# Cross-attention with top-p experts on one core: the first expert's weights loaded before column block three (the fourth), its split in place during the weighted sums, half units weighted in twos, and another TensorE order

**Profiler page.** One profiled execution on the slowest core, in us unless ns is written; L12 is line 12 of the kernel. 1 busy time (PEld: TensorE's weight loads), 2 busy tenths in 40 slices (PEclk: granted clock), 3 DMA queues, 4 the chain that ended last, 5 costly groups with the idle time before them and its releaser, 6 DMA issues.

```text
span 225.0 us, 3306 instructions
## 1 busy us (share of the span) xinstructions
PE 210.2 (93%) x1187; PEld 168.3 (75%) x1187; DVE 133.4 (59%) x309; ACT 88.9 (40%) x185; POOL 4.8 (2%) x14
## 2 busy tenths in 40 slices
PE   7899999999959999679979999999999999999992
PEld 7753736557336768579868899898998998989991
DVE  2723332355378556622658868687777777785543
ACT  2120514213434353253245454636454554535221
POOL 7100000000000000000000000000000000000000
PEclk9999999999997999967999999999999999999998
DMA  6998999999999993000001625061060000000002
GB/s 225 415 420 292 310 410 362 396 397 419 416 408 409 418 415 125 0 0 4 0 0 31 252 52 227 3 224 57 15 267 0 0 0 1 3 0 0 0 0 85
DMA packets 9159, 39.70 MB, mean 176 GB/s; under 512 B 1144, under 2 KB 1592, under 8 KB 9144
## 3 DMA queue, kind: packets, MB, share of 16 engines
q1 hardware_dynamic: 8892, 39.27, 45.4%
q10 hardware_dynamic: 252, 0.23, 0.3%
HBM read 39.03 MB, written 0.46 MB: 176 GB/s over the span
## 4 chain that ended last, share of the span: by engine, by line
PE 51%; DVE 1%; issue 1%; ACT 1%; DVEq 0%
PE scores L846 26%; PE ptb L882 17%; PE ob L846 7%; PE tail L887 1%; DVE rows L771 0%; ACT hhi L433 0%; DVE rows L696 0%; DVE rows L687 0%; DVE hlo L702 0%; PE scores L778 0%; DVE xnT L766 0%; ACT rows L444 0%; DVEq L64 0%; PE mb L778 0%; DVEq L694 0%
## 5 line engine op out<-in xcount | busy, mean ns | idle before, releaser
L846 PE MATMUL scores<-x2hi,whi 128*128 128x448 f32 (+1 forms) x116 | 41.1, 354 | 0.5 <-issue 0.5
L433 ACT CAST hhi<-rows 128x448 fp32r<-128x448 f32 (+1 forms) x37 | 19.0, 516 | 52.6 <-DVE rows L696 50.6
L846 PE MATMUL scores<-x2lo,whi 128*128 128x448 f32 (+1 forms) x116 | 39.8, 343 | 0.0
L846 PE MATMUL scores<-x2hi,wlo 128*128 128x448 f32 (+1 forms) x116 | 39.8, 343 | 0.0
L702 DVE TENSOR_TENSOR hlo<-rows,hhi 128x448 fp32r<-128x448 f32 (+1 forms) x37 | 20.7, 561 | 18.9 <-ACT hhi L433 18.9
L882 PE MATMUL ptb<-hhi,whi 128*128 128x448 f32 (+1 forms) x74 | 25.8, 348 | 5.2 <-DVE hlo L702 5.2
L612 DVE TENSOR_TENSOR wlo<-ring,whi 128x768 fp32r<-128x768 f32 x28 | 26.8, 957 | 5.0 <-ACT whi L360 3.2
L882 PE MATMUL ptb<-hhi,wlo 128*128 128x448 f32 (+1 forms) x74 | 25.5, 344 | 0.0
L882 PE MATMUL ptb<-hlo,whi 128*128 128x448 f32 (+1 forms) x74 | 25.3, 342 | 0.0
L846 PEld LDWEIGHTS scores<-x2hi,whi 128*128 128x128 f32 x116 | 22.5, 194 | 3.3 <-issue 1.9
L917 PE MATMUL ob<-rows,probsT 125*64 125x256 f32 x192 | 23.4, 402 | 0.0
(11 more groups left out here) (158 smaller groups left out, 262.7 us busy)
## 6 DMA issues: line engine op xcount, KB each, us to landing
rows<-ctx_n SPq DMA_DIRECT2D x24, 512.0 KB, 14.9
ring<-wffn SPq DMA_DIRECT2D x14, 768.0 KB, 6.5
ring<-ctx_t SPq DMA_DIRECT2D x8, 1000.0 KB, 9.4
ring<-ctx_t SPq DMA_DIRECT2D x8, 500.0 KB, 6.6
first<-wffn SPq DMA_DIRECT2D x2, 768.0 KB, 12.0
wp<-wproj SPq DMA_DIRECT2D x1, 768.0 KB, 5.3
x<-xp SPq DMA_DIRECT2D x1, 512.0 KB, 3.6
wp<-wproj SPq DMA_DIRECT2D x1, 256.0 KB, 7.5
```

Of the source, the lines that this page charges most:

```text
L433: act.copy(hhi[s % 2][:, t], hid[s % 2][:, t]).then_inc(hhi_done, 1)
L846: ins = mm(dst, w[k], xx[:, k, t], start=n == 0, stop=n == 3 * KD - 1)
```

**Starting point.**

| quantity | value |
|---|---|
| time, median of 3 runs | 227.48 us (227.26 to 227.55) |
| the profiled execution's own time | 226.78 us |
| its span | 225.0 us |
| PE busy | 210.2 us (93%) |
| DVE busy | 133.4 us (59%) |
| ACT busy | 88.9 us (40%) |
| TensorE clock granted, mean | 0.974 |
| data moved | 39.70 MB, mean 176 GB/s |

**Computes.**

```python
def reference(x, ctx, mask, wq, wk, wv, wo, router_w, gate_w, up_w, down_w):
    # x (8,56,256), ctx (8,1500,256); wq..wo (256,256)
    # router_w (8,256), gate_w and up_w (8,512,256), down_w (8,256,512); float32
    h = layernorm(x)
    q, k_new, v_new = h @ wq.T, h @ wk.T, h @ wv.T
    k, v = concat([ctx, k_new], 1), concat([ctx, v_new], 1)
    attn = softmax(q @ k.T / 16)
    x = x + (attn @ v) @ wo.T
    h = layernorm(x).reshape(448, 256)
    w = top_p_weights(softmax(h @ router_w.T), 0.9)      # (448, 8)
    for e in range(8):
        y = (silu(h @ gate_w[e].T) * (h @ up_w[e].T)) @ down_w[e].T
        out = out + y * w[:, e:e+1]
    return x + out
```

**Modification.**

`first` now lies on wlo0, so that the low part of its weights is written over them. It is loaded ahead of column block three (numbered from 0, so the fourth) instead of behind block seven; its four splits are made two each in pairs 1 and 2 instead of between the maxima of pair 3. The second expert's two halves are loaded before and after the rows of the last pair. The half units of the first expert are weighted, rounded and reduced in twos (448 columns in one operation); the last attention output is scaled by ScalarE; gate and up go through their x2lo products last; and the three engines' orders at the start of the expert phase are new.

```diff
+BATCHES = [(s, s + 1) for s in range(0, HALVES, 2)] + [(s,) for s in range(HALVES, LAST + 1)]
+DOUBLES = HALVES // 2
...
-        wlo0 = sb("wlo0", [P, WCOLS], F32R)
         with nc.sbuf_tensor("first", [P, WCOLS], F32) as first:
             pass
-        wlo = [wlo0, sb("wlo1", [P, WCOLS], F32R)]
+        wlo = [sb(f"wlo{i}", [P, WCOLS], F32R) for i in range(2)]
...
+        rinv_ready = sem("rinv_ready")
...
-        def token_parts(s):
-            return [EARLY, LATE] if s == LAST else [STEPS[s][1]]
+        def batch_of(s):
+            return s // 2 if s < HALVES else s - DOUBLES
+        def batch_parts(b):
+            return [EARLY, LATE] if BATCHES[b][-1] == LAST else [ALL]
+        def hidden_cols(s):
+            if s < HALVES:
+                return [EARLY if s % 2 == 0 else LATE]
+            return batch_parts(batch_of(s))
+        def weight_cols(b):
+            if b >= DOUBLES:
+                return None
+            return EARLY if 2 * b < IC else LATE
+        def sw_of(s):
+            return sw[batch_of(s) if s < HALVES else s % SWS][:, hidden_cols(s)[0] if s < HALVES else ALL]
+        def pairs_of(ap):
+            return ap.rearrange("p (n t) -> p n t", n=2)
...
@@ -294,6 +316,7 @@
             load_rows(0, 0)
             load_rows(1, 0)
             load_rows(0, 1)
+            load_first()
             for part in range(2):
                 load_columns(3, part)
             sp.dma_start(wp[:, 3, :, :], wproj[:, 3]).then_inc(wo_in, 16)
...
-            load_first()
-            for pair in (2, 3):
-                for part in range(SB):
-                    for b in (2 * pair, 2 * pair + 1):
-                        load_rows(b, part)
-            for e in range(1, E):
-                load_expert(e)
+            for part in range(SB):
+                for b in (4, 5):
+                    load_rows(b, part)
+            load_expert(1, 0)
+            for part in range(SB):
+                for b in (6, 7):
+                    load_rows(b, part)
+            load_expert(1, 1)
+            for e in range(2, E):
+                for part in range(2):
...
-                if m == PAIRS - 1:
-                    for u in range(IC):
-                        split_hi(u)
...
                 act.activation(probs[:, KV:KV + P], tails[:, :], ACT.Exp, bias=nm[:, n:n + 1],
                                accum_out=rs[:, 4 * n + 3:4 * n + 4]).then_inc(exp_done, 1)
+                if n in (1, 2):
+                    for u in (2 * n - 2, 2 * n - 1):
+                        split_hi(u)
                 for j in (0, 2):
                     act.wait_ge(pt_ps, 4 * n + j + 1)
                     if n >= 1 and j == 0:
...
-            def hidden_hi(s):
-                for i, t in enumerate(token_parts(s)):
-                    act.wait_ge(hid_done, s + 1 + i)
-                    if s >= 2:
-                        act.wait_ge(down_done, s - 1)
-                    act.copy(hhi[s % 2][:, t], hid[s % 2][:, t]).then_inc(hhi_done, 1)
+            def hidden_hi(b):
+                for i, t in enumerate(batch_parts(b)):
+                    act.wait_ge(hid_done, b + 1 + i)
+                    if b >= 2:
+                        act.wait_ge(down_done, BATCHES[b - 2][-1] + 1)
+                    act.copy(hhi[b % 2][:, t], hid[b % 2][:, t]).then_inc(hhi_done, 1)
             def router_rows_to_sbuf(g):
...
+                    act.wait_ge(hid_done, IC * (e - 1))
                 act.copy(wbs[e % 2][:, t], src).then_inc(wb_ready, 1)
             router_exp(1)
             act.activation(idle[0:PT, :], rt[0:PT, 0, 1:2], ACT.Silu)
             split_hi(IC)
             split_hi(IC + 1)
+            act.wait_ge(pv_ps, PAIRS)
+            act.wait_ge(rinv_ready, 1)
+            act.wait_ge(oT_ps, PAIRS - 1)
+            act.activation(on[:, :], ob[:, 0:D], ACT.Copy, scale=rinv[:, PAIRS - 1:PAIRS]).then_inc(on_ready, 1)
+            attention_to_sbuf(PAIRS - 1)
             silu(0)
-            attention_to_sbuf(PAIRS - 1)
             router_rows_to_sbuf(0)
+            split_hi(IC + 2)
             silu(1)
             weights_to_sbuf(0, wb_early, EARLY, 1)
-            hidden_hi(0)
+            split_hi(IC + 3)
             silu(2)
-            hidden_hi(1)
-            silu(3)
             act.wait_ge(x2T_ps, 3)
             act.copy(x2hi[:, :, 2 * PT:4 * PT].rearrange("p k (nh s) -> p k nh s", nh=4),
                      late_halves()).then_inc(x2hi_ready, 1)
-            hidden_hi(2)
-            hidden_hi(3)
+            silu(3)
+            hidden_hi(0)
+            silu(4)
+            act.activation(idle[0:PT, :], rt[0:PT, 0, 1:2], ACT.Exp)
             router_exp(2)
             router_exp(3)
-            silu(4)
+            hidden_hi(1)
             silu(5)
-            split_hi(IC + 2)
             silu(6)
+            router_rows_to_sbuf(1)
             silu(7)
-            router_rows_to_sbuf(1)
+            weights_to_sbuf(0, wb_ps[:, LATE], LATE, 2)
             silu(8)
-            weights_to_sbuf(0, wb_ps[:, LATE], LATE, 2)
+            hidden_hi(2)
+            weights_to_sbuf(1, wb_ps, ALL, 3)
+            hidden_hi(3)
             silu(9)
             hidden_hi(4)
+            split_hi(2 * IC)
             hidden_hi(5)
-            weights_to_sbuf(1, wb_ps, ALL, 3)
-            split_hi(IC + 3)
-            for s in (6, 7, 8):
-                hidden_hi(s)
-            split_hi(2 * IC)
-            hidden_hi(9)
             split_hi(2 * IC + 1)
             for s in range(10, LAST + 1):
                 u = STEPS[s][0]
                 silu(s)
-                hidden_hi(s)
+                hidden_hi(batch_of(s))
                 if u % IC == IC - 1 and IC < u < UNITS - 1:
                     e = u // IC + 1
...
                 dve.wait_ge(exp_done, 4 * o + 4)
                 link(dve.tensor_reduce(rsum[:, o:o + 1], rs[:, 4 * o:4 * o + 4], AXX, ALU.add))
-                link(dve.reciprocal(rinv[:, o:o + 1], rsum[:, o:o + 1]))
+                if o == PAIRS - 1:
+                    dve.reciprocal(rinv[:, o:o + 1], rsum[:, o:o + 1]).then_inc(rinv_ready, 1)
+                else:
+                    link(dve.reciprocal(rinv[:, o:o + 1], rsum[:, o:o + 1]))
...
                 for j in range(SB):
-                    if m == PAIRS - 1:
-                        split_lo(j)
                     dve.wait_ge(score_ps, SB * n + j + 1)
                     dve.tensor_reduce(mx[:, 4 * n + j:4 * n + j + 1], score_bank(j), AXX, ALU.max)
...
                     layernorm(x1, x, x + 1, xn2_ready)
+                if n in (1, 2):
+                    for u in (2 * n - 2, 2 * n - 1):
+                        split_lo(u)
                 if 0 <= r:
                     router_weights(r, r + 1)
...
                 dve.wait_ge(up_ready, s + 1)
-                if s >= SWS:
-                    dve.wait_ge(hid_done, s - SWS + 1)
-                dve.tensor_tensor(sw[s % SWS][:, t], sil[s % 2][:, t], up_bank(s), ALU.mult).then_inc(sw_done, 1)
-            def weighted(s):
+                if s >= HALVES:
+                    dve.wait_ge(hid_done, s - HALVES + 1)
+                dve.tensor_tensor(sw_of(s), sil[s % 2][:, t], up_bank(s), ALU.mult).then_inc(sw_done, 1)
+            def weighted(b):
+                s = BATCHES[b][-1]
                 e = STEPS[s][0] // IC
                 dve.wait_ge(sw_done, s + 1)
-                if STEPS[s][0] % IC == 0:
-                    dve.wait_ge(wb_ready, s // IC + 1)
-                for t in token_parts(s):
-                    dve.tensor_tensor(hid[s % 2][:, t], sw[s % SWS][:, t], wbs[e % 2][:, t],
-                                      ALU.mult).then_inc(hid_done, 1)
-            def hidden_lo(s):
-                for i, t in enumerate(token_parts(s)):
-                    dve.wait_ge(hhi_done, s + 1 + i)
-                    dve.tensor_tensor(hlo[s % 2][:, t], hid[s % 2][:, t], hhi[s % 2][:, t].bitcast(F32),
+                if b % 2 == 0 and (b < DOUBLES or STEPS[s][0] % IC == 0):
+                    dve.wait_ge(wb_ready, b // 2 + 1 if b < DOUBLES else e + 2)
+                if b < DOUBLES:
+                    w = wbs[0][:, weight_cols(b)].rearrange("p (n t) -> p n t", n=1).broadcast_to([P, 2, HT])
+                    dve.tensor_tensor(pairs_of(hid[b % 2]), pairs_of(sw[b]), w, ALU.mult).then_inc(hid_done, 1)
+                else:
+                    for t in batch_parts(b):
+                        dve.tensor_tensor(hid[b % 2][:, t], sw_of(s)[:, t], wbs[e % 2][:, t],
+                                          ALU.mult).then_inc(hid_done, 1)
+            def hidden_lo(b):
+                for i, t in enumerate(batch_parts(b)):
+                    dve.wait_ge(hhi_done, b + 1 + i)
+                    dve.tensor_tensor(hlo[b % 2][:, t], hid[b % 2][:, t], hhi[b % 2][:, t].bitcast(F32),
                                       ALU.subtract).then_inc(hlo_done, 1)
             softmax_sums(PAIRS - 1)
-            split_lo(3)
             router_max(1)
```

(122 more changed lines are left out.)

**After the run.** The edit saved 6.3% of the run time.

| | before | after |
|---|---|---|
| time, median | 227.51 us (227.26 to 228.63, 4 runs) | 213.45 us (213.35 to 213.54, 4 runs) |
| ratio, 95% interval | | 0.9373 [0.9342, 0.9404] |
| profiled execution: span | 225.0 us | 211.3 us |
| PE busy | 210.2 us (93%) | 204.9 us (97%) |
| DVE busy | 133.4 us | 133.2 us |

A forecast was written before the change was run, and what follows sets the result against it. TensorE (PE) was taken to set the pace in both stretches: 4.1 - 1.3 = 2.8 us in the last score block plus 9.1 - 3.0 = 6.1 us in the expert phase, so 227.48 - 8.9 = 218.6 us, range 214.5 to 222.0.

The forecast's parts named there:

- both sources of the gain: Last score block, 2.8 us left after late columns, and start of the expert phase, 6.1 us left after new waits.
- 1.3 us for columns that would come late: Last scores: 0.7 MB of the early load not fitting the transfer hole delays the last columns about 1.3 us; PE waits.
- 3 us of new waits in the expert phase: Start of expert phase: VectorE, with about 20 us of work in fixed order, causes 3 us of new waits, subtracted from 9.1.
- early weights take away the wait of 2.49 us and the slow weighted sum behind it: Last score block: PE's 2.49 us idle before the tail product and 1.60 us of slow weighted sum vanish, at most 4.1 us.
- its way to slower: Transfers pushed back the full 3.8 us, last scores waiting, VectorE queue adding idle time and low clock: about 229 us; slower 0.05.
- the halves weighted in twos save VectorE operations: Start of expert phase: weighting halves in twos saves VectorE operations, helping remove 5.6 us of PE idle; no size of its own.
- the low clock is worth 3.5 us in the expert phase: Start of expert phase, 83.49 to 121.86 us: granted clock of 0.91 is worth another 3.5 us beside 5.6 us idle.

**Why the prediction was wrong.**

It forecast 218.6 us, 8.9 us faster, with a range from 214.5; the kernel took 213.45 us, 14.1 us faster. The direction held, and so did both sources of the gain. Two terms of the sum, both subtractions, were mis-sized: 1.3 us for columns that would come late, and 3 us of new waits in the expert phase. Without them the sum would have been 4.1 + 9.1 = 13.2 us, or 214.3 us. Of the 0.8 us beyond that the profiled executions show 0.6: 4.22 us against 4.1 ahead of the expert phase, and 9.57 against 9.1 in it.

**Main cause of the gain.** TensorE's new order at the start of the expert phase, with the vector engines' orders that feed it, took 9.57 us out of that phase's first 38.37. PE had idled for 5.6 us there (0.16 are left), nearly all of it before products that waited for the split of a hidden block, as PE's waits from 83 to 122 us of the kernel before show:

```profile
PE ptb L882 <- DVE hlo L702: 5.2, 6, 2.0
```

The other 4.1 us are less busy time for the same products; most of it is the granted clock, which went from a mean of 0.91 to 1.00. With the new expert phase and the old load the kernel took 218.11 us, 0.958 of the kernel before. The other third of the gain is the first expert's weights: with their load and splits moved alone it took 224.03 us, 0.984 of the kernel before.

**That early weights take away the wait of 2.49 us and the slow weighted sum behind it: right.** Weighted sum 7.00 to 5.40 us, wait 2.49 to 0; the expert phase starts 4.22 us earlier, and 4.1 had been put as the most. The cause is the arrival of the weights, not the place of the splits: with the weights early and the splits still between VectorE's maxima the kernel took 213.48 us.

**That the load would put off the last columns by 1.3 us: wrong.** The last scores had no wait. The prediction looked at one hole in the transfers (a stretch in which the queue moves less than it could), around 21 us, let it take 0.9 of the 1.57 MB, and carried the other 0.7 MB on to the end of the attention phase. Neither step was sound: 0.7 MB at the trace's 410 GB/s are 1.7 us and not 1.3, and there were more holes. Busy time by window of the kernel before, the last figure GB/s:

```profile
20.00:21.00 1.00, 1.00 (x5) 0.29 (x2) 0.17 (x1) 0.00 (x0) 0.00 (x0) 1.00 0.63 250
...
22.00:23.00 1.00, 1.00 (x5) 0.61 (x4) 0.27 (x1) 0.00 (x0) 0.00 (x0) 1.00 0.68 164
...
26.00:28.00 2.00, 1.80 (x12) 1.26 (x11) 0.69 (x1) 2.00 (x7) 0.00 (x0) 1.00 0.87 155
...
34.00:40.00 6.00, 6.00 (x53) 3.91 (x53) 1.52 (x6) 2.47 (x8) 0.00 (x0) 1.00 0.96 355
```

and of the changed kernel:

```profile
20.00:21.00 1.00, 1.00 (x5) 0.30 (x2) 0.30 (x1) 0.00 (x0) 0.00 (x0) 1.00 1.06 426
...
22.00:23.00 1.00, 1.00 (x5) 0.71 (x4) 0.39 (x1) 0.00 (x0) 0.00 (x0) 1.00 1.00 408
...
26.00:28.00 2.00, 1.79 (x13) 1.26 (x12) 0.69 (x1) 2.00 (x9) 0.00 (x0) 1.00 1.01 420
...
34.00:40.00 6.00, 6.00 (x54) 3.91 (x53) 2.63 (x6) 3.92 (x10) 0.00 (x0) 1.00 1.01 416
```

From 20 to 24 us 0.77 MB more were moved, from 26 to 28 us 0.53 MB (2 x (420 - 155) KB), from 34 to 40 us 0.37 MB, and 0.1 MB less in between: the whole 1.57 MB was taken in by 40 us. The share of busy DMA engines hid this, since 0.87 and 0.96 look nearly full; the GB/s told it. With the load ahead of the last columns, where no such hole was left, PE waited 3.97 us and the kernel took 218.31 us: the full 3.8 us that the prediction had priced as its way to slower, and even so far from its 229 us. The Trainium skill, "DMA: Bandwidth & Descriptors", section "Queues, rings and completion order", says that each DMA engine consumes its descriptors in ring order; the trace agrees, as 1.57 MB at some 410 GB/s are 3.8 us, near the 3.97 us that PE waited with the columns behind them.

**That 3 us of new waits would be left in the expert phase: wrong, and the larger miss.** PE's waits there are 0.16 us. DVE was as busy as before (20.29 against 20.35 us), so the thought that it has much to do in a fixed order was true, but it set no wait: each block was ready before PE came to it. DVE's timeline of the changed kernel, then PE's:

```profile
88.30 0.63 DVE L740 TENSOR_TENSOR hlo<-rows,hhi 128x448 fp32r<-128x448 f32 x1
...
92.08 0.63 DVE L740 TENSOR_TENSOR hlo<-rows,hhi 128x448 fp32r<-128x448 f32 x1 [0.72 <-ACT hhi L460]
```

```profile
90.14 0.35 PE L910 MATMUL ptb<-hhi,whi 128*128 128x224 f32 x1
...
94.23 0.28 PE L910 MATMUL ptb<-hhi,whi 128*128 128x224 f32 x1
```

The first two hidden blocks are split by 88.93 us and needed at 90.14, the next two by 92.71 and needed at 94.23: a slack of 1.2 and 1.5 us. With those products moved ahead of gate/up work and the logits, in TensorE's order alone, PE waited 1.65 and 2.57 us and the kernel took 219.22 us. The prediction put a flat allowance where the lengths in the trace of the kernel before could have been laid out step by step; that such a layout would have come out right was not tried.

**That the halves weighted in twos save VectorE operations: true and of little weight.** With each weighting, rounding and reduction of two half units done as two operations at the same places, the kernel took 213.85 us, 0.4 more than the 213.45 of the changed kernel, with PE still free of waits.

**That the low clock is worth 3.5 us in the expert phase: right, as far as it can be read.** Busy time by window of the kernel before, the clock ahead of the last two figures:

```profile
97.00:104.00 7.00, 6.34 (x34) 6.28 (x33) 0.47 (x2) 3.21 (x7) 0.00 (x0) 0.51 0.01 2
98.00:104.00 6.00, 5.34 (x26) 5.28 (x27) 0.47 (x2) 2.22 (x6) 0.00 (x0) 0.50 0.01 3
```

The clock was at 0.50, which is 1.2 GHz, for nearly 7 us behind PE's longest wait there, and 7 us at 0.51 lose some 3.4 us. The Trainium skill, "TensorE: Matmul & The Clock Gate", section "Part 1: The HAM clock gate", says that PE's clock has two states, 1.2 and 2.4 GHz, and that the choice follows how busy PE has been. The trace agrees: the granted clock was 0.50 from 98 to 104 us and 1.00 from 104 us on. The changed kernel, at 1.00 throughout, has 4.1 us less busy time for the same products, so that some 0.6 us of it has no cause that a run here shows.

**Left open.** How the 9.57 us of the expert phase divide between TensorE's order and the orders on VectorE and ScalarE that feed it was not tried; its look-ahead is needed (5.8 us go without it), but TensorE's new order was not run on the old orders of the other two. The last attention output scaled by ScalarE, and the x2lo products put last, were not tried alone either.

**What to carry to other kernels.**

When a load is moved forward in a nearly full queue, add up the GB/s that each window lacks against the trace's best steady rate (here some 410), up to the next deadline, and see whether the shortfall takes in the load's bytes. Here 1.57 MB ahead of such holes made the last scores wait for nothing, and behind them they cost 3.97 us. For a new engine order, lay the consumer's start beside the producer's end for each block, instead of subtracting an allowance. An idle PE can cost twice, as the wait and as the slow clock behind it: here 5.6 us of idle time went with some 3.4 us lost to the clock.

**What the hardware showed beyond expectation.**

The slow clock did not follow the length of a wait. With the load and the splits undone a wait of 2.04 us was followed by a weighted sum of 7.91 us; in the kernel before 2.49 us were followed by 7.00. With the load ahead of the last columns two waits of 1.00 and 2.97 us were followed by one of 5.40 us in the profiled execution, which took 217.35 us at a mean clock of 0.999. The other three executions of that same kernel took 218.04 to 218.65 us at a mean clock of 0.989 to 0.991. So one and the same kernel can meet a slow spell in one execution and not in the next; where it lay in those three was not profiled.
